# Router logits as eight more columns of two projections, and full 128-column transposes with one copy for both

## The chip, the cores and the metric

The kernel runs on one core of a Trainium2 chip. Its time is the device time of one execution in microseconds, the median of three runs. The core has five engines that work side by side and wait for each other by semaphores: PE (TensorE, matmuls and transposes, results in PSUM), ACT (ScalarE), DVE (VectorE), POOL (GpSimd, which cannot read PSUM) and SP (SyncE, which here issues transfers).

## The reference, cut to what matters

64 sequences of 125 tokens and 192 channels go through a token stage, then two attentions and two feed-forward parts, these four with a residual:

```python
h = tok(x)                                   # conv of 7 taps, pointwise, relu, pool by 2, real part of a 2D DFT, norm: 62 tokens
h = h + attn0(_layernorm(h))                 # 8 heads of 64, relative positions (a skewed second score), values of 96
h = h + ffn0(_layernorm(h))                  # 192 -> 2 x 512 -> 192, ternary weights, activations rounded to 8 bits
h = h + attn1(_layernorm(h))                 # 12 heads of 16 with 4 key heads, rotary: (... @ Wo.T)
y = _layernorm(h)
route = softmax(y @ router_w + router_b)     # 8 experts
h = h + max(route) * expert[argmax(route)](y)   # silu(y @ w1) * (y @ w2) @ w3
```

Everything is fp32, except where the code says bf16 (the rounded activations, the ranks of the router).

## The kernel before

Two sequences make a tile: 2 x 64 lanes, 62 of each 64 used, so that a tile's rows fill the 128 partitions. There are 32 tiles. Each tile goes through five groups of stages, whose names begin with t (token stage), a (first attention), f (first feed-forward), b (second attention) and r (router). They are software-pipelined: a function `overlapped` takes, for each engine, a list of pairs (late, stage), written by hand, and runs the list once a turn, each stage on the tile that lies `late` turns back. Seven turns are written out, then a loop runs the steady turns, then six more turns drain the pipeline. So one turn works on tiles of all groups, its order on each engine is that of the list, and only semaphores tie the engines together. After the turns an expert phase runs 34 steps on rows that the router has sorted by expert in DRAM (`routed`).

The names that the text needs:

- Token stage. SP loads x_tok (both sequences, 125 x 2 x 192) with one transfer. PE's t_transpose puts channels on partitions in four passes (channels 0 to 127 and 128 to 191 of each sequence); ACT copies xT_lo and, in two copies, xT_hi, then writes the middle tap of the convolution to conv_lo (line 1007) and, in two copies, to conv_hi (1011). DVE adds the other six taps, conv_lo and conv_hi in turn (1270, 1274), three pairs right behind the moments of res_b and three after qr. PE's t_dft takes hT (relu of the pooled rows) in three matmuls, t_dft_seq follows; DVE's stats_t (1255) reads the result.
- First attention. ACT's a_in and PE's a_transpose give a_xT in three ACT copies, one of which puts the upper 64 channels a second time on the other half of the partitions. a_project (c_wq, c_wk) needs a_xT. PE's a_relative gives the scores against relative positions; ACT copies them to rel_tok, SP writes them to DRAM (rel_scores) and reads them back skewed (rel_skew); PE's a_add_relative adds them to the scores, DVE takes the maximum (1334), and o (1346) are the values of the heads.
- Second attention. DVE's res_b (1413) is the residual after the feed-forward part; its moments meanvar_f go to POOL, whose stage f_scale makes var_f, neg_mean_f, rstd_f and norm_shift_f (lines 537 to 543, one column each). ACT's b_in (1104) needs norm_shift_f. PE's b_transpose, ACT's b_xT and PE's b_project (288 columns: queries, keys, values) follow, DVE's b_rotate makes rot_c and rot_s from them, and at the end of the tile b_output (192 columns) and DVE's res_m (1482) add the result to res_b.
- Router. ACT's moe_row is the normalised res_m; PE's r_transpose and ACT's two r_xT copies turn it, PE's r_route multiplies it with the router's weights c_rw, DVE's lg (1494) adds the bias; DVE finds chosen (1504), PE's r_rank counts rows by expert, DVE's place (1512) to slot_now (1521) give each row its place, and POOL scatters the rows to `routed`.

In the trace an fp32 matmul shows as two, so the timelines count twice as many as the code writes (b_output's two are x4 there).

## Time and profile before

| | |
|---|---|
| median of 3 runs | 1147.58 us (1145.1 to 1148.45) |
| span of the profiled execution | 1143.6 us, granted TensorE clock 0.989 |
| busy: PE, weight loads | 1027.4 us (90%), 782.2 us (68%) |
| busy: DVE, ACT, POOL | 823.1 (72%), 767.0 (67%), 392.9 us (34%) |
| steady turns, 100 to 850 us | PE 702.55 of 750 us busy, DVE 616.90, ACT 605.06, POOL 300.15, clock 1.00 |

The profile is of one execution, and the span runs from its first to its last instruction; the runs' times are some microseconds above it. A timeline row gives start and length in us, engine, line of the kernel, operation, what it writes from what, and, in brackets, how long the engine stood idle before it and what ended that. The chain of waits is followed back from the last instruction: at each step to whatever released it, or to the instruction before it on the same engine.

### The profile page before, as it was taken

What the parts mean: (1) busy time and instruction counts of PE and PEld (TensorE: products, weight loads), DVE (VectorE), ACT (ScalarE), POOL (GpSimd) and SP (SyncE); (2) the same over time, 40 slices, a digit from 0 to 9 for tenths busy, and PEclk for the clock granted to TensorE, in tenths of its full rate; (3) what the DMA queues carried; (4) which work ended last, traced back from release to release, by engine and by line L of the source; (5) the groups of instructions that cost most, each with busy time, mean ns of one, the idle gap of its engine ahead of it and who ended that gap; (6) DMA issues with size and microseconds to landing.
All of it is one profiled execution on the core that took longest, in us unless ns stands there. A gap on an engine that the chain in (4) does not pass through costs nothing.

```text
span 1143.6 us, 31757 instructions
## 1 busy us (share of the span) xinstructions
PE 1027.4 (90%) x9690; PEld 782.2 (68%) x9723; DVE 823.1 (72%) x2769; ACT 767.0 (67%) x2257; POOL 392.9 (34%) x1193
## 2 busy tenths in 40 slices
PE   3769989999999999999999999999999888999995
PEld 2546666766676666666766666767666677888884
DVE  2547878888888887888888888888887554555553
ACT  2447878877788878887888888878787532333331
POOL 2013333444344433333434434443344211222222
PEclk9989999999999999999999999999999999999999
DMA  6361111111111111111111111111111550122221
GB/s 228 115 174 35 35 42 40 47 40 40 40 40 40 51 47 40 49 46 41 40 40 40 40 40 40 47 40 40 40 42 41 138 175 29 54 61 59 59 58 38
DMA packets 75316, 67.29 MB, mean 59 GB/s; under 512 B 39373, under 2 KB 64752, under 8 KB 75152
## 3 DMA queue, kind: packets, MB, share of 16 engines
q1 hardware_dynamic: 65856, 51.16, 15.4%
q0 software_dynamic: 3680, 9.38, 2.3%
q10 hardware_dynamic: 5744, 6.29, 2.0%
q8 instruction: 20, 0.33, 0.1%
...
## 4 chain that ended last, share of the span: by engine, by line
PE 41%; issue 21%; DMA 11%; DVE 11%; ACT 8%; POOL 3%; SPq 3%; POOLq 1%; DVEq 0%; ACTq 0%
PE bank_a L611 23%; DMA rel_skew<-rel_scores 6%; PE bank_b L611 5%; DMA rel_scores<-rel_tok 5%; PE bank_t L611 5%; PE bank_a L614 4%; PE bank_b L614 3%; ACT a_xT L960 2%; DVE o L1346 2%; PE bank_f L611 1%; DVE res_a L1316 1%; SPq L436 1%; ACT rel_tok L960 1%; ACT f_sq L1140 1%; ACT p L1167 1%
## 5 line engine op out<-in xcount | busy, mean ns | idle before, releaser
L1270 DVE SCALAR_TENSOR_TENSOR conv_lo<-xT_lo,c_taps,conv_lo 128x248 f32<-128x248 f32 x192 | 90.3, 470 | 29.0 <-ACT conv_hi L1011 29.0
L611 PE MATMUL bank_a<-a_xT,c_wq 64*128 64x128 f32 (+1 forms) x512 | 75.2, 289 | 17.8 <-ACT a_xT L960 17.8
L1215 ACT ACTIVATE e_tanh<-bank_a 128x512 f32<-128x512 f32 x34 | 20.3, 597 | 99.8 <-PE bank_a L611 99.8
L611 PEld LDWEIGHTS bank_a<-a_xT,c_wq 64*128 64x128 f32 (+1 forms) x512 | 63.0, 192 | 29.2 <-issue 19.6
L526 POOL TENSOR_TENSOR var_y<-ssq_y,c_eps 128x1 f32<-128x1 f32 x32 | 10.6, 331 | 198.8 <-ACT f_sq L1140 198.8
L611 PE MATMUL bank_a<-e_xT,w_now 128*128 128x128 f32 x544 | 68.8, 280 | 6.9 <-DVE e_gate L1574 1.4
L611 PE MATMUL bank_a<-c_wv,a_xT 64*64 64x384 f32 (+1 forms) x512 | 74.1, 503 | 0.7 <-ACT rel_tok L960 0.7
L611 PEld LDWEIGHTS bank_a<-e_xT,w_now 128*128 128x128 f32 x544 | 63.3, 191 | 15.9 <-issue 13.2
L611 PE MATMUL bank_a<-a_xT,c_wk 64*128 64x128 f32 (+1 forms) x512 | 70.0, 283 | 0.0
L611 PE MATMUL bank_a<-c_wo,oT 128*128 128x192 f32 x384 | 67.8, 326 | 0.0
L1274 DVE SCALAR_TENSOR_TENSOR conv_hi<-xT_hi,c_taps,conv_hi 128x124 f32<-128x124 f32 x192 | 65.4, 341 | 0.0
L611 PEld LDWEIGHTS bank_a<-a_xT,c_wk 64*128 64x128 f32 (+1 forms) x512 | 63.3, 193 | 0.0
L1569 DVE COPY w_now<-w_sb 128x512 f32 x34 | 14.5, 427 | 65.8 <-PE bank_a L611 64.6
L611 PEld LDWEIGHTS bank_a<-c_wo,oT 128*128 128x128 f32 x384 | 61.6, 190 | 0.1
L960 ACT ACTIVATE vBD<-bank_b 64x48 f32<-64x48 f32 x128 | 26.4, 206 | 48.6 <-PE bank_b L611 47.5
L1072 ACT ACTIVATE p<-bank_a,max 128x62 f32<-128x62 f32 x256 | 55.2, 336 | 0.2 <-DVE max L1334 0.2
L611 PE MATMUL bank_a<-rel_skew,ident 128*128 128x496 f32 x64 | 36.0, 643 | 19.4 <-DMA rel_skew<-rel_scores 19.1
L611 PE MATMUL bank_b<-w_sb,e_y 128*128 x272 | 50.0, 327 | 2.0 <-DVE e_row L1589 2.0
L1454 DVE TENSOR_REDUCE max<-bank_b 128x8 f32<-128x496 f32 x32 | 21.6, 674 | 37.5 <-PE bank_b L611 37.5
L601 POOL TENSOR_TENSOR pool_spare<-half 128x1 f32<-128x1 f32 x34 | 6.2, 183 | 121.3 <-DVE e_row L1589 121.3
L611 PEld LDWEIGHTS bank_a<-c_wv,a_xT 64*64 64x64 f32 (+1 forms) x512 | 22.2, 133 | 37.5 <-issue 36.5
L611 PEld LDWEIGHTS bank_b<-w_sb,e_y 128*128 128x128 f32 x272 | 43.4, 190 | 2.4 <-issue 2.3
...
## 6 DMA issues: line engine op xcount, KB each, us to landing
...
```

What stands on the lines that cost most here:

```text
L436: sp.dma_start(rel_skew[TP * b:TP * b + TP, :, :, :].rearrange("p a h s -> p (a h) s"), bass.AP(rel_dram.tensor, b * TP * 2 * RW + T - 1, ...
L611: return nc.tensor.matmul(dst, lhsT, rhs, start=start, stop=stop)
L614: return nc.tensor.transpose(dst, src, ident[0:src.shape[0], 0:src.shape[0]] if idn is None else idn)
L960: return nc.scalar.activation(dst, src, ACT.Copy)
L1072: last = nc.scalar.activation(p0[:, h, 0:T], pa1[:, h * T:(h + 1) * T], ACT.Exp, bias=max0[:, h:h + 1])
L1140: nc.scalar.activation(f_sq[:, :], f_y[:, :], ACT.Square, accum_out=ssq["y"][:, :]).then_inc(var_ready["y"], 1)
L1215: nc.scalar.activation(e_tanh[:, :], pa0[:, :], ACT.Tanh, scale=0.5).then_inc(e_tanhr, 1)
L1270: c.mark(v.scalar_tensor_tensor(conv_lo[:, :, :], xT_lo[:, :, k:k + PAIRS], c_taps[:, 0, k:k + 1], conv_lo[:, :, :], ALU.mult, ALU.add))
L1274: ins = v.scalar_tensor_tensor(conv_hi[:, :], xT_hi[:, k:k + PAIRS], c_taps[:, 1, k:k + 1], conv_hi[:, :], ALU.mult, ALU.add)
L1346: last = v.tensor_tensor(o0[:, :, :].rearrange("p (h a) d -> p h a d", a=2)[:, :, h2, :], heads[h2][:, :, 0:DV], inv0[:, h2, :].unsqueeze( ...
L1454: c.mark(v.tensor_reduce(max1[:, 0:2 * REP], outer, axis=AX.X, op=ALU.max, negate=True))
L1569: v.tensor_copy(w1_now[:, :], weights_of(e, 0)).then_inc(e_lo_set, 1)
```

## The change

Router logits. The layer norm ahead of the router is affine in res_m, so with router weights whose columns are centred (rw_centred) the logits are rstd_b times (res_b + attention output) times these weights, plus the bias. The attention's share is eight more columns of b_output, whose weights (Wo times rw_centred) PE makes once, in fold_router. The share of res_b is eight more columns of b_project, which works on the normalised b_in, and so has to be multiplied by the deviation of res_b: a new POOL operation deviation_f in f_scale, ahead of norm_shift_f, and a new DVE operation in b_rotate. res_b and res_m become 200 columns wide. r_transpose, r_route and ACT's r_xT copies go; r_rank moves behind b_output and into another PSUM bank.

Transposes. Where the second transpose of 192 channels took 64 columns, it now takes channels 64 to 191, so that the upper 64 lie on the upper partitions and one ACT copy of 128 x 256 serves. This holds for a_xT (three copies become one), e_xT of the expert phase, b_xT, f_xqT, oT1, qT1 (two become one), xT_hi and the middle tap of conv_hi (two become one), and t_transpose (four passes become three); hT takes one copy more, and t_dft two matmuls instead of three. x_tok is loaded by two transfers, one for each group of channels.

The core of the diff (left out: declarations, slices renamed, the same merging of copies elsewhere, tables and weights prepared on the host):

```diff
-                sp.dma_start(x_tok[:, :, :], src.rearrange("b s c -> s b c")).then_inc(x_loaded, 16)
+                for at, part in ((slice(0, 2 * P), slice(0, P)), (slice(2 * P, 2 * D), slice(P, D))):
+                    sp.dma_start(x_tok[:, at].rearrange("s (b c) -> s b c", b=2),
+                                 src[:, :, part].rearrange("b s c -> s b c")).then_inc(x_loaded, 16)
...
+            sp.dma_start(c_wo1_back[:, :, :], wo1_back).then_inc(w_b, 16)
...
                     pool.wait_ge(var_eps[k], 3 * m + 3)
+                    if k == "f":
+                        pool.tensor_tensor(out=deviation[:, :], in0=var[k][:, :], in1=rstd[k][:, :],
+                                           op=ALU.mult).then_inc(deviation_ready, 1)
                     pool.tensor_tensor(out=shift[k][:, :], in0=neg_mean[k][:, :], in1=rstd[k][:, :],
                                        op=ALU.mult).then_inc(shift_ready[k], 1)
...
                 pool.wait_ge(r_slot, m + 1)
                 pool.wait_ge(r_row, m + 1)
+                pool.wait_ge(b_out, m + 1)
                 pool.wait_ge(b_kept, m + 1)
...
                 xpose(dst[:, 0:P], src[:, 0:P])
-                xpose(dst[0:KB, P:2 * P], src[:, P:D]).then_inc(sig, 1)
+                xpose(dst[:, P:2 * P], src[:, KB:D]).then_inc(sig, 1)
...
+            def fold_router():
+
+                pe.wait_ge(w_b, LOADS_B)
+                pe.wait_ge(wtern, 2)
+                for i, cols in enumerate((slice(0, P), slice(KB, D))):
+                    for kt in range(KT):
+                        last = mm(pb1[:, i * NE:(i + 1) * NE], c_wo1_back[:, kt, cols], rw_centred[:, kt, :],
+                                  start=kt == 0, stop=kt == KT - 1)
+                last.then_inc(setup_pe, 1)
...
                 for b in range(2):
-                    xpose(pt[:, b * SEQ:(b + 1) * SEQ], x_tok[:, b, 0:P])
-                for b in range(2):
-                    last = xpose(pt[0:KB, (2 + b) * SEQ:(3 + b) * SEQ], x_tok[:, b, P:D])
-                last.then_inc(t_xpose, 1)
+                    xpose(pt[:, b * SEQ:(b + 1) * SEQ], x_tok[:, b * P:(b + 1) * P])
+                xpose(pt[:, 2 * SEQ:3 * SEQ], x_tok[:, 2 * P:2 * D]).then_inc(t_xpose, 1)
...
                 pe.wait_ge(t_h, m + 1)
                 mm(pt[:, 0:D], hT[:, 0:2, :].rearrange("p b s -> p (b s)"), c_dft[:, 0, :], stop=False)
-                for b in range(2):
-                    mm(pt[b * TP:(b + 1) * TP, 0:D], hT[:, 2, :], c_dft[:, 1 + b, :], start=False).then_inc(t_z, 1)
+                mm(pt[:, 0:D], hT[:, 2:4, :].rearrange("p b s -> p (b s)"), c_dft[:, 1, :], start=False).then_inc(t_z, 1)
...
-                    last = mm(pb0[:, 0:QKV1], b_xT[:, kt, :], c_wqkv1[:, kt, :], start=kt == 0, stop=kt == KT - 1)
+                    last = mm(pb0[:, 0:QKV1 + NE], b_xT[:, kt, :], c_wqkv1[:, kt, :], start=kt == 0, stop=kt == KT - 1)
...
-                    last = mm(pb0[:, 0:D], oT1[:, kt, :], c_wo1[:, kt, :], start=kt == 0, stop=kt == KT - 1)
+                    last = mm(pb0[:, 0:D + NE], oT1[:, kt, :], c_wo1[:, kt, :], start=kt == 0, stop=kt == KT - 1)
...
-            def r_transpose(m):
-                fill_before("r_transpose", m)
-                pe.wait_ge(b_out, m + 1)
-                ahead = m + R_BEHIND + 1
-                pe.wait_ge(a_v1r, min(ahead, TILES) if isinstance(m, int) else ahead)
-                xpose_rows(pa0, moe_now, r_xpose)
-
-            def r_route(m):
-                fill_before("r_route", m)
-                pe.wait_ge(r_xTr, m + 1)
-                for kt in range(KT):
-                    last = mm(pa0[:, LG:LG + NE], r_xT[:, kt, :], c_rw[:, kt, :], start=kt == 0, stop=kt == KT - 1)
-                last.then_inc(r_l, 1)
...
             def r_rank(m):
                 fill_before("r_rank", m)
                 pe.wait_ge(r_onehot, m + 1)
-                mm(pa0[:, RK:RK + NE + 1], c_tri16[:, :], chosen[:, :])
-                mm(pa0[:, TT:TT + NE + 1], ones16[:, :], chosen[:, :]).then_inc(r_ranked, 1)
+                mm(pb1[:, RK:RK + NE + 1], c_tri16[:, :], chosen[:, :])
+                mm(pb1[:, TT:TT + NE + 1], ones16[:, :], chosen[:, :]).then_inc(r_ranked, 1)
...
             overlapped(pe, (
                 (3, a_project), (5, b_transpose), (4, a_output), (5, b_project), (3, a_relative), (2, t_pointwise),
                 (5, b_transpose_qk), (3, a_project_v), (4, f_transpose_x), (5, b_scores), (4, f_project_up),
-                (4, f_project_gate), (3, a_scores), (6, r_transpose), (3, a_add_relative), (2, t_dft), (6, r_route),
+                (4, f_project_gate), (3, a_scores), (3, a_add_relative), (2, t_dft),
                 (5, b_probs_transpose), (2, t_dft_seq), (3, a_probs_transpose), (5, b_values), (3, a_values),
-                (5, b_transpose_o), (6, r_rank), (4, f_transpose_y), (1, t_transpose), (5, b_output),
+                (5, b_transpose_o), (4, f_transpose_y), (1, t_transpose), (5, b_output), (6, r_rank),
                 (3, a_transpose_heads), (2, a_transpose), (4, f_down)))
             fill_bank(33)
 
...
-                for b in range(2):
-                    last = copy(xT_hi[b * KB:(b + 1) * KB, HALO:HALO + SEQ], pt[0:KB, (2 + b) * SEQ:(3 + b) * SEQ])
-                last.then_inc(t_xT, 1)
+                copy(xT_hi[:, HALO:HALO + SEQ], pt[:, 2 * SEQ:3 * SEQ]).then_inc(t_xT, 1)
...
-                for b in range(2):
-                    r = slice(b * KB, (b + 1) * KB)
-                    last = nc.scalar.activation(conv_hi[r, :], pt[0:KB, (2 + b) * SEQ:(2 + b) * SEQ + PAIRS],
-                                                ACT.Identity, scale=tap[r, 1, :], bias=bias[r, 1, :])
-                last.then_inc(t_mtap, 1)
+                nc.scalar.activation(conv_hi[:, :], pt[:, 2 * SEQ:2 * SEQ + PAIRS],
+                                     ACT.Identity, scale=tap[:, 1, :], bias=bias[:, 1, :]).then_inc(t_mtap, 1)
...
                 nc.scalar.activation(hT[:, 0:2, 0:T], pooled[:, 0:2, :], ACT.Relu, bias=c_bpw[:, 0:1])
-                nc.scalar.activation(hT[:, 2, 0:T], pooled[:, 2, :], ACT.Relu, bias=c_bpw[:, 1:2]).then_inc(t_h, 1)
+                for b in range(2):
+                    r = slice(b * KB, (b + 1) * KB)
+                    last = nc.scalar.activation(hT[r, 2 + b, 0:T], pooled[r, 2, :], ACT.Relu, bias=c_bpw[r, 1:2])
+                last.then_inc(t_h, 1)
...
             def a_copy_x(m):
                 act.wait_ge(a_xpose, m + 1)
-                copy(a_xT[:, 0, :], pa0[:, 0:P])
-                copy(a_xT[0:KB, 1, :], pa0[0:KB, P:2 * P])
-                copy(a_xT[KB:P, 1, :], pa0[0:KB, P:2 * P]).then_inc(a_xTr, 1)
+                copy_rows(a_xT, pa0, a_xTr)
...
-            def r_copy_x(m):
-                act.wait_ge(r_xpose, m + 1)
-                copy_rows(r_xT, pa0, r_xTr)
...
                 dve.wait_ge(wtern, 1)
+                dve.wait_ge(setup_pe, 3)
+                v.scalar_tensor_tensor(rw_centred[:, :, :], pb1[:, 0:NE].unsqueeze(1).broadcast_to([P, KT, NE]), -1.0 / D,
+                                       c_rw[:, :, :], ALU.mult, ALU.add).then_inc(wtern, 1)
...
+                dve.wait_ge(deviation_ready, m + 1)
+                c.mark(v.tensor_scalar(res_b[:, D:D + NE], pb0[:, QKV1:QKV1 + NE], deviation[:, :], None, ALU.mult))
                 c.mark(v.tensor_tensor(rot_c[:, :, :], qk, c_rope[:, 0:1, :].broadcast_to([P, n, HD]), ALU.mult))
-                c.mark(v.tensor_tensor(rot_s[:, :, 0:hd], qk[:, :, hd:HD],
-                                       c_rope[:, 1:2, 0:hd].broadcast_to([P, n, hd]), ALU.mult))
-                c.link(v.tensor_tensor(rot_s[:, :, hd:HD], qk[:, :, 0:hd],
-                                       c_rope[:, 1:2, hd:HD].broadcast_to([P, n, hd]), ALU.mult))
+                halves = qk.rearrange("p h (a d) -> p h a d", a=2)
+                c.link(v.tensor_tensor(rot_s[:, :, :].rearrange("p h (a d) -> p h a d", a=2), halves[:, :, ::-1, :],
+                                       c_rope[:, 1:2, :].broadcast_to([P, n, HD]).rearrange("p h (a d) -> p h a d", a=2), ALU.mult))
...
-                v.tensor_tensor(res_m[:, :], res_b[:, :], pb0[:, 0:D], ALU.add).then_inc(b_yread, 1)
+                v.tensor_tensor(res_m[:, :], res_b[:, :], pb0[:, 0:D + NE], ALU.add).then_inc(b_yread, 1)
...
-                dve.wait_ge(r_l, m + 1)
-                c.link(v.tensor_tensor(lg[:, :], pa0[:, LG:LG + NE], c_rb[:, :], ALU.add))
+                dve.wait_ge(shift_ready["b"], m + 1)
+                c.link(v.scalar_tensor_tensor(lg[:, :], res_m[:, D:D + NE], rstd["b"][:, :], c_rb[:, :], ALU.mult, ALU.add))
```

The order on the engines. Names are those of the kernel, with digits left out. POOL at the end of a turn, from the scatter of the router's rows to the scaling of res_b, before:

```order
L580 TENSOR_TENSOR pool_spare<-half 128x1
L581 DMA routed<-moe_row,slot_now 38016x386
L537 TENSOR_TENSOR var_f<-meanvar_f,c_eps 128x1
L538 TENSOR_TENSOR neg_mean_f<-meanvar_f,c_eps 128x1
L541 TENSOR_TENSOR rstd_f<-var_f,half 128x1
L543 TENSOR_TENSOR norm_shift_f<-neg_mean_f,rstd_f 128x1
```

and after:

```order
L591 TENSOR_TENSOR pool_spare<-half 128x1
L592 DMA routed<-moe_row,slot_now 38016x386
L544 TENSOR_TENSOR var_f<-meanvar_f,c_eps 128x1
L545 TENSOR_TENSOR neg_mean_f<-meanvar_f,c_eps 128x1
L548 TENSOR_TENSOR rstd_f<-var_f,half 128x1
L551 TENSOR_TENSOR deviation_f<-var_f,rstd_f 128x1
L553 TENSOR_TENSOR norm_shift_f<-neg_mean_f,rstd_f 128x1
```

One operation more stands between rstd_f and norm_shift_f.

ACT between the copies of the first attention's input (a_xT) and b_in, before:

```order
L960 ACTIVATE a_xT<-bank_a 128x128
L960 ACTIVATE a_xT<-bank_a 64x128 x2
L1007 ACTIVATE conv_lo<-bank_t,c_taps 128x248
L1011 ACTIVATE conv_hi<-bank_t,c_taps 64x124 x2
L960 ACTIVATE oT<-bank_a 128x512
L1104 ACTIVATE b_in<-res_b,norm_shift_f,rstd_f 128x192
```

and after:

```order
L969 ACTIVATE a_xT<-bank_a 128x256
L1013 ACTIVATE conv_lo<-bank_t,c_taps 128x248
L1015 ACTIVATE conv_hi<-bank_t,c_taps 128x124
L969 ACTIVATE oT<-bank_a 128x512
L1108 ACTIVATE b_in<-res_b,norm_shift_f,rstd_f 128x192
```

a_xT and conv_hi (the middle tap) each come down to one instruction ahead of b_in.

PE at the end of a turn, from the transposes of the second attention's output (o) on, before:

```order
L614 MATMUL bank_b<-ident,o 128x128
L614 MATMUL bank_b<-ident,o 64x128
L611 MATMUL bank_a<-chosen,c_tri 128x9
L611 MATMUL bank_a<-chosen,ones 128x9
L614 MATMUL bank_f<-ident,f_yq 128x128 x4
L655 ISA
L614 MATMUL bank_t<-ident,x_tok 128x125 x2
L614 MATMUL bank_t<-ident,x_tok 64x125 x2
L611 MATMUL bank_b<-c_wo,oT 128x192 x2
```

and after:

```order
L625 MATMUL bank_b<-ident,o 128x128 x2
L625 MATMUL bank_f<-ident,f_yq 128x128 x4
L681 ISA
L625 MATMUL bank_t<-ident,x_tok 128x125 x3
L622 MATMUL bank_b<-c_wo,oT 128x200 x2
L622 MATMUL bank_b<-chosen,c_tri 128x9
L622 MATMUL bank_b<-chosen,ones 128x9
```

The two matmuls of the ranks (chosen) stand behind b_output (c_wo, now 200 columns), and x_tok takes three transposes.

## Rows read from the trace of the kernel before

**Rows 1.** The page's busy times, PE and its weight loads first:

```profile
PE 1027.4 (90%) x9690; PEld 782.2 (68%) x9723; DVE 823.1 (72%) x2769; ACT 767.0 (67%) x2257; POOL 392.9 (34%) x1193
```

**Rows 2.** Timeline of DVE, first and last of 24 steady maxima; start, length, engine, line, operation:

```profile
190.50 0.68 DVE L1334 TENSOR_REDUCE max<-bank_a 128x8 f32<-128x496 f32 x1
...
812.49 0.68 DVE L1334 TENSOR_REDUCE max<-bank_a 128x8 f32<-128x496 f32 x1 [0.77 <-PE bank_a L611]
```

**Rows 3.** Chain of waits, 500 to 556 us, DRAM write and read back; start, length, what:

```profile
534.25 2.60 DMA rel_scores<-rel_tok
...
537.50 3.86 DMA rel_skew<-rel_scores
```

**Rows 4.** Instructions by line and form, ACT, 100 to 850 us; busy, mean ns, idle before:

```profile
L1104 ACT ACTIVATE b_in<-res_b,norm_shift_f,rstd_f 128x192 f32<-128x192 f32 x27 | 14.8, 547 | 17.4 <-POOL norm_shift_f L543 17.3
```

**Rows 5.** Timeline of PE, 517.5 to 528.6 us:

```profile
521.60 0.90 PE L611 MATMUL bank_b<-c_wo,oT 128*128 128x192 f32 x4
...
524.93 1.15 PE L611 MATMUL bank_a<-a_xT,c_wq 128*128 128x128 f32 x8 [0.55 <-ACT a_xT L960]
...
527.80 0.27 PE L611 MATMUL bank_a<-a_xT,c_wk 64*128 64x128 f32 x1
528.16 0.43 PE L614 MATMUL bank_b<-ident,b_in 128*128 128x128 f32 x2
```

**Rows 6.** Timeline of ACT, 515 to 535 us:

```profile
524.08 0.71 ACT L960 ACTIVATE a_xT<-bank_a 128x128 f32<-128x128 f32 x3
...
525.28 0.90 ACT L1011 ACTIVATE conv_hi<-bank_t,c_taps 64x124 f32<-64x124 f32 x2
...
527.49 0.55 ACT L1104 ACTIVATE b_in<-res_b,norm_shift_f,rstd_f 128x192 f32<-128x192 f32 x1 [0.69 <-POOL norm_shift_f L543]
```

**Rows 7.** Timeline of DVE, 515 to 528 us, moments of res_b and the steps of conv:

```profile
525.85 0.18 DVE L1257 BATCH_NORM_AGGREGATE meanvar_f<-stats_f 128x2 f32<-128x6 f32 x1
...
526.28 0.48 DVE L1270 SCALAR_TENSOR_TENSOR conv_lo<-xT_lo,c_taps,conv_lo 128x248 f32<-128x248 f32 x1 [0.25 <-ACT conv_hi L1011]
526.67 0.34 DVE L1274 SCALAR_TENSOR_TENSOR conv_hi<-xT_hi,c_taps,conv_hi 128x124 f32<-128x124 f32 x1
526.93 0.47 DVE L1270 SCALAR_TENSOR_TENSOR conv_lo<-xT_lo,c_taps,conv_lo 128x248 f32<-128x248 f32 x1
...
527.58 0.47 DVE L1270 SCALAR_TENSOR_TENSOR conv_lo<-xT_lo,c_taps,conv_lo 128x248 f32<-128x248 f32 x1
527.96 0.34 DVE L1274 SCALAR_TENSOR_TENSOR conv_hi<-xT_hi,c_taps,conv_hi 128x124 f32<-128x124 f32 x1
```

**Rows 8.** Timeline of POOL, 514 to 532 us:

```profile
526.12 0.18 POOL L537 TENSOR_TENSOR var_f<-meanvar_f,c_eps 128x1 f32<-128x1 f32 x1 [0.65 <-DVE meanvar_f L1257]
526.26 0.18 POOL L538 TENSOR_TENSOR neg_mean_f<-meanvar_f,c_eps 128x1 f32<-128x1 f32 x1
526.52 0.67 POOL L541 TENSOR_TENSOR rstd_f<-var_f,half 128x1 f32<-128x1 f32 x1
527.26 0.19 POOL L543 TENSOR_TENSOR norm_shift_f<-neg_mean_f,rstd_f 128x1 f32<-128x1 f32 x1
527.71 0.39 POOL L537 TENSOR_TENSOR var_b<-meanvar_b,c_eps 128x1 f32<-128x1 f32 x1 [0.25 <-issue]
528.05 0.30 POOL L538 TENSOR_TENSOR neg_mean_b<-meanvar_b,c_eps 128x1 f32<-128x1 f32 x1
```

**Rows 9.** Timeline of DVE, 515 to 528 us, single operations:

```profile
517.87 0.16 DVE L1373 TENSOR_TENSOR qscale_y<-inv_unit_y,rstd_y 128x1 f32<-128x1 f32 x1
518.13 0.37 DVE L1255 BATCH_NORM_STATS2 stats_t<-bank_t 128x6 f32<-128x192 f32 x1
...
522.58 0.15 DVE L1512 TENSOR_TENSOR place<-filled,bank_a 128x9 f32<-128x9 f32 x1
```

**Rows 10.** Timeline of SP, 18 to 30 us:

```profile
22.42 0.34 SPq L383 DMA_DIRECT2D x_tok<-in_x  x1
```

**Rows 11.** Timeline of DVE, 951 to 952 us:

```profile
951.32 0.17 DVE L1494 TENSOR_TENSOR lg<-bank_a,c_rb 128x8 f32<-128x8 f32 x1 [4.72 <-PE bank_a L611]
```

159 lines of the change are left out of this document (81 added, 78 removed).

## The prediction

> **What bounds the kernel now.** I read the page's busy shares first, then the chain of waits over two turns of the loop, then the timelines of the engines at the places where that chain changes hands. PE is busy 90% of the span [rows 1], which suggests that PE work is the price of everything. The chain says otherwise. A turn of the steady loop takes 27.04 us (23 turns between the two maxima of [rows 2]), and it is a closed ring: DVE's maximum of the first attention, DVE's dense stretch up to the moments of res_b, four small POOL operations, ACT's b_in, PE's b_transpose with a_output, b_project and a_relative behind it, ACT's rel_tok, the DRAM write of rel_scores (2.60) and the skewed read back (3.86 in this turn) [rows 3], PE's a_add_relative, and DVE's maximum again. From turn to turn every segment repeats to a few hundredths, but for the read back and the first DVE segment.
>
> The link that matters is POOL to ACT to PE. ACT stands idle ahead of b_in for 17.4 us in 27 turns, nearly all put down to POOL's norm_shift_f [rows 4]. PE waits there too: a_project's last matmul starts at 527.80, and there pairs of matmuls follow each other by 0.11, so the next could start near 527.91, but b_transpose starts at 528.16 [rows 5], when b_in (527.49 to 528.04) [rows 6] is done. So PE has 0.25 us to spare there in every turn, and whatever makes PE or ACT faster between o and b_transpose only lengthens that wait.
>
> **What it saves.** PE loses, per turn, the r_transpose and r_route passes, two of six t_dft passes and one of four x_tok transposes; by the distance of their starts to the next ones this is about 1.1 us. ACT loses some 1.7 us of copies: two of three a_xT copies (three take 0.71), one of two conv_hi (two take 0.90) [rows 6], one xT_hi, both r_xT and one of each merged pair, against one hT more. On the ring these are worth nothing: a_xT gives its wait of 0.55 [rows 5] to PE, which then waits longer for b_in; r_transpose lies ahead of a_add_relative, under the read back; the other transposes and copies end ahead of something later. One saving is on the ring: in twelve of 24 steady turns PE's t_dft_seq ends last ahead of stats_t. In the turn shown stats_t starts 0.26 after qscale_y [rows 9]; an independent operation could follow 0.11 after (var_f to neg_mean_f on POOL take 0.14). So up to 0.15 in every second turn, **-0.08** a turn.
>
> **What it adds on the ring, term by term.**
> (a) deviation_f, a POOL operation ahead of norm_shift_f, which b_in waits for. A free POOL operation holds its successor 0.14 (var_f 526.12, neg_mean_f 526.26) [rows 8].
> (b) An effect that the diff doesn't name. DVE's conv_lo and conv_hi steps come right behind the moments of res_b, and POOL's chain runs beside them. Side by side [rows 7, 8]: a POOL operation issued while such a step runs ends 0.05 behind the end of the step. var_b ends at 528.10, the conv_lo ahead of it at 528.05; neg_mean_b 528.35, conv_hi 528.30; norm_shift_f 527.45, conv_lo 527.40; and the longer rstd_f ends 0.43 behind the conv_lo that ends at 526.76. Today var_f and neg_mean_f escape, because DVE's first conv_lo waits 0.25 for ACT's conv_hi copies and starts at 526.28, behind both [rows 7, 8]. Those copies end at 526.18 [rows 6]. With one a_xT copy (0.3 less) and one conv_hi copy (0.45 less) they end near 525.4, before the moments do, and conv_lo starts about 0.08 ahead of the moments' end (526.03), as independent DVE work does behind an aggregate. Then, counted from the moments' end with today's spacing of the steps (0.39 and 0.26 in turn) [rows 7], they end at 0.39, 0.65, 1.04, 1.30, 1.69 and 1.95; var_f ends at 0.44, neg_mean_f at 0.70, rstd_f at 1.04 + 0.43 = 1.47, deviation_f at 1.74, norm_shift_f at 2.00. Today norm_shift_f ends at 1.42. So (a) and (b) together: **+0.58** a turn. Bounds: +0.14, if conv starts no earlier or costs nothing; +0.85, if one more step has to pass.
>
> The Trainium skill (SBUF — State Buffer, "Who interferes with whom") states what would stand behind this: VectorE and GpSimd share a port pair, a VectorE instruction with two SBUF inputs contends with a GpSimd instruction that reads SBUF, and the second to issue blocks until the first is done. The trace agrees (the 0.05 above). By that rule the change turns var_f and neg_mean_f from the first to issue into the second, which is the same +0.58; without it the term would be +0.14.
>
> (c) b_project, 288 to 296 columns: four passes take 1.06 from start to start of the next group, so 0.03. (d) lg as a scalar-tensor-tensor and res_m 8 columns wider: 0.02. (e) r_rank behind b_output. DVE's place follows o at 522.58 [rows 9]. b_output's four passes start at 521.60 [rows 5], the last of them about 0.6 later, and the two r_rank passes then end near 522.5. That is just in time: 0 to 0.1, I take 0.03. Queued behind place on DVE are res_m and res_b, on the ring. deviation's user, a DVE operation of 8 columns in b_rotate (some 0.2), is balanced by rot_s, two operations made one; DVE waits for PE before its next hand-over.
>
> Sum a turn: 0.58 + 0.03 + 0.02 + 0.03 - 0.08 = **+0.58**. It acts in tiles 3 to 28, where conv steps lie beside POOL's chain: 26 x 0.58 = 15.1 us. In tiles 0 to 2 conv starts late, while the first stages still fill; 0.14 each, **+0.4**.
>
> **Ends.** Prologue: SP issues one transfer per 0.43 to 0.47 us up to x_tok of the second tile at 22.42 [rows 10], and PE waits for that. A second half of x_tok for tiles 0 and 1 and wo1_back put three issues ahead of its end: +1.35, less about 0.55 of transposes and copies saved behind it, +0.2 for the centred router weights on DVE: **+0.9** (0 to 1.6). fold_router's eight narrow passes, under 1 us, fall into PE's wait for the first rel_scores. Tail: in tiles 30 and 31 there is little other PE work, so place waits for r_rank behind b_output by about 0.7 and 0.6, and deviation adds 0.14 twice; the last tile's logits (lg at 951.32 after 4.72 of idle DVE [rows 11]) no longer go through scatter, copy, transposes and passes: -1.2. Together **+0.4** (-1 to +1.5). In the expert phase (34 steps, DVE and PE in turn) only e_xT's copies change, which nothing waits for: 0.
>
> Total: 15.1 + 0.4 + 0.9 + 0.4 = +16.8 us. The profiled span is 1143.6, so 1160.4; the median of the runs lies 4.0 above that span, so about **1164.5**.
>
> **Rivals.**
> R1, faster: PE is the bound after all. Its 1.1 us in 27 turns give 30 us, 1118; if only a_xT's 0.3 counts, 8 us, 1139.5. For it: PE's 90%. Against it: the 0.25 ahead of b_transpose, the idle time ahead of b_in, and segments that don't vary. Chance 0.12. The Trainium skill (Perfetto Trace Analysis, "Identifying the Most-Contended Engine") says that matmul busy share is no measure of nearness to the limit and points to the weight loads' share instead; here that is 68% [rows 1], against PE as the bound.
> R2, no change: deviation hides, and the savings at stats_t and the last logits pay for the ends. It needs POOL not to be the last to arrive at b_in; 1148, within 0.3% (3.4 us, about what a measurement of this kernel can tell from no change). Chance 0.12.
> R3, slower by less: conv does not hold POOL, or starts no earlier, and only 0.14 counts. Per turn 0.14 + 0.03 + 0.02 + 0.03 - 0.08 = 0.14, times 26 is 3.6, with 0.4, 0.9 and 0.4: +5.3, 1153. Chance 0.16; a quarter of it within 0.3%.
> R4, slower by more: place waits for r_rank in every turn. It decides once r_rank ends later than o, which by (e) is near; each 0.3 is 8 us, 1173. Chance 0.05.
> My forecast has 0.55; its own range is 1158 to 1171. The range reaches down to R2 and R3, 1147 to 1171, and leaves out R1, R4 and the low part of R2. Faster 0.12; same 0.12 + 0.04 = 0.16; slower 0.55 + 0.12 + 0.05 = 0.72.
>
> **What would show it.** In the profile after: ACT's idle time ahead of b_in grows from 0.69 in the turn shown to about 1.2 or more; norm_shift_f ends near 2.0 behind the moments of res_b; var_f and neg_mean_f last 0.3 to 0.4 instead of 0.18; the first conv_lo no longer waits for conv_hi; PE's wait moves from a_xT to b_in; a steady turn takes about 27.6. If var_f stays at 0.18 though conv_lo starts ahead of it, R3 holds. If the turn is shorter than 27.04 with the read back at its old length, the ring was read wrongly. A read back that changes by 0.2 a turn would move the time by 5 us and would be neither.

## The result and the profile after

| | before | after |
|---|---|---|
| median of the runs | 1147.59 us (4 runs, 1145.1 to 1148.45) | 1159.93 us (4 runs, 1157.63 to 1161.39) |
| ratio, 95% interval | | 1.0107 [1.0081, 1.0133] |
| span of the profiled execution | 1143.6 us, clock 0.989 | 1155.6 us, clock 0.986 |
| steady turn, mean of 23 | 27.04 us | 27.48 us |

The change makes the kernel slower by 12.3 us; the forecast was 16.9 slower. Among the runs further down, one execution of the kernel before (1914.4 us) and one of slots_tap_slower (1569.0 us) took far longer than all others, and the ratios leave them out. The engines' work did shrink, as the page's busy times of after show beside [rows 1]:

```profile
PE 993.4 (86%) x9414; PEld 774.2 (67%) x9447; DVE 835.2 (72%) x2772; ACT 712.5 (62%) x1901; POOL 398.9 (35%) x1219
```

PE does 34 us less and ACT 54.5 us less, and the kernel takes longer. The place is the one that the prediction named. Timeline of POOL after (start, length, engine, line, operation), which answers to [rows 8]:

```profile
530.27 0.33 POOL L544 TENSOR_TENSOR var_f<-meanvar_f,c_eps 128x1 f32<-128x1 f32 x1 [0.63 <-DVE meanvar_f L1258]
530.55 0.30 POOL L545 TENSOR_TENSOR neg_mean_f<-meanvar_f,c_eps 128x1 f32<-128x1 f32 x1
530.93 0.69 POOL L548 TENSOR_TENSOR rstd_f<-var_f,half 128x1 f32<-128x1 f32 x1
531.70 0.19 POOL L551 TENSOR_TENSOR deviation_f<-var_f,rstd_f 128x1 f32<-128x1 f32 x1
531.85 0.30 POOL L553 TENSOR_TENSOR norm_shift_f<-neg_mean_f,rstd_f 128x1 f32<-128x1 f32 x1
```

Timeline of DVE after, the same stretch, which answers to [rows 7]:

```profile
530.00 0.18 DVE L1258 BATCH_NORM_AGGREGATE meanvar_f<-stats_f 128x2 f32<-128x6 f32 x1
...
530.09 0.46 DVE L1271 SCALAR_TENSOR_TENSOR conv_lo<-xT_lo,c_taps,conv_lo 128x248 f32<-128x248 f32 x1
530.47 0.34 DVE L1275 SCALAR_TENSOR_TENSOR conv_hi<-xT_hi,c_taps,conv_hi 128x124 f32<-128x124 f32 x1
...
531.76 0.34 DVE L1275 SCALAR_TENSOR_TENSOR conv_hi<-xT_hi,c_taps,conv_hi 128x124 f32<-128x124 f32 x1
```

The first conv_lo waits for nothing now and starts 0.09 ahead of the end of the moments (530.18); before it started 0.25 behind it. var_f ends at 530.60, the conv_lo at 530.55; neg_mean_f at 530.85, conv_hi at 530.81; norm_shift_f at 532.15, conv_hi at 532.10. norm_shift_f ends 1.97 to 1.99 behind the moments (forecast 2.00, before 1.42) in every one of tiles 0 to 28. Timeline of ACT after, against [rows 6]: all copies done early, then 2.44 of waiting.

```profile
528.07 0.38 ACT L969 ACTIVATE a_xT<-bank_a 128x256 f32<-128x256 f32 x1
...
528.80 0.46 ACT L1015 ACTIVATE conv_hi<-bank_t,c_taps 128x124 f32<-128x124 f32 x1
...
532.18 0.55 ACT L1108 ACTIVATE b_in<-res_b,norm_shift_f,rstd_f 128x192 f32<-128x192 f32 x1 [2.44 <-POOL norm_shift_f L553]
```

Instructions by line and form after, 100 to 850 us (busy, mean ns, idle time before and what ended it). ACT's wait ahead of b_in was 17.4 us [rows 4]. PE, which waited 0.55 a turn for a_xT [rows 5], now waits for b_in (last line; the line of the same group before follows by itself):

```profile
L1108 ACT ACTIVATE b_in<-res_b,norm_shift_f,rstd_f 128x192 f32<-128x192 f32 x27 | 14.8, 547 | 64.8 <-POOL norm_shift_f L553 64.8
...
L622 PE MATMUL bank_a<-a_xT,c_wq 128*128 128x128 f32 x216 | 31.1, 287 | 5.9 <-ACT a_xT L969 5.6
...
L625 PE MATMUL bank_b<-ident,b_in 128*128 128x128 f32 x54 | 11.7, 299 | 29.3 <-ACT b_in L1108 29.3
```

```profile
L614 PE MATMUL bank_b<-ident,b_in 128*128 128x128 f32 x27 | 8.8, 326 | 2.4
```

Timeline of DVE after, the two maxima that answer to [rows 2]:

```profile
189.06 0.68 DVE L1335 TENSOR_REDUCE max<-bank_a 128x8 f32<-128x496 f32 x1
...
821.18 0.67 DVE L1335 TENSOR_REDUCE max<-bank_a 128x8 f32<-128x496 f32 x1
```

The 23 turns between them, cut at the hand-overs of the ring (means from the timelines of both kernels, us):

| segment of the ring | before | after | moved | forecast |
|---|---|---|---|---|
| maximum to stats_t | 3.03 | 3.09 | +0.06 | -0.08 |
| stats_t to res_m (o, place) | 5.42 | 5.41 | -0.01 | +0.03 |
| res_m to res_b (moments_b) | 1.45 | 1.44 | -0.01 | +0.02 |
| res_b to the end of norm_shift_f | 2.45 | 3.00 | +0.55 | +0.58 |
| to b_transpose | 0.72 | 0.70 | -0.02 | 0 |
| to a_relative (b_project) | 3.29 | 3.31 | +0.02 | +0.03 |
| to the end of the DRAM write | 5.40 | 5.41 | +0.01 | 0 |
| skewed read back | 4.16 | 3.97 | -0.19 | 0 |
| a_add_relative to maximum | 1.13 | 1.14 | +0.01 | 0 |

Put together: the first of these maxima comes 1.44 earlier than before, the 23 turns add 10.13, the next three turns 1.90 (the maximum of tile 31 is 10.59 late), the drain to the expert phase 2.12, and the last but one write of the output, which takes 2.35 where it took 3.02, gives 0.7 back; 12.0 between the spans.

### The profile page after: what moved, and what is told of

Read it like the earlier page. It is cut to its first block, busy times and chain, and to the rows that moved or that the text cites. A ratio compares the mean times of both kernels' runs of the same rounds, so it can differ in the third digit from the quotient of the medians.

```text
span 1155.6 us, 30975 instructions
## 1 busy us (share of the span) xinstructions
PE 993.4 (86%) x9414; PEld 774.2 (67%) x9447; DVE 835.2 (72%) x2772; ACT 712.5 (62%) x1901; POOL 398.9 (35%) x1219
## 4 chain that ended last, share of the span: by engine, by line
PE 30%; issue 24%; DVE 17%; ACT 9%; POOL 9%; DMA 6%; SPq 2%; POOLq 1%; DVEq 1%; ACTq 0%
PE bank_a L622 15%; PE bank_b L622 6%; PE bank_t L622 4%; DMA rel_skew<-rel_scores 3%; PE bank_b L625 3%; DMA rel_scores<-rel_tok 2%; POOL rstd_f L548 2%; DVE o L1347 2%; PE bank_f L622 2%; ACT p L1171 2%; ACT b_in L1108 1%; ACT f_sq L1144 1%; ACT f_tanh L1140 1%; DVE stats_t L1256 1%; POOL rstd_y L519 1%
## 5 line engine op out<-in xcount | busy, mean ns | idle before, releaser
L533 POOL TENSOR_TENSOR var_y<-ssq_y,c_eps 128x1 f32<-128x1 f32 x32 | 14.5, 454 | 205.6 <-ACT f_sq L1144 205.6
L1108 ACT ACTIVATE b_in<-res_b,norm_shift_f,rstd_f 128x192 f32<-128x192 f32 x32 | 17.5, 547 | 78.5 <-POOL norm_shift_f L553 78.5
```

Source lines behind the costliest of these rows:

```text
L1108: nc.scalar.activation(dst, src, ACT.Identity, scale=rstd[k][:, :], bias=shift[k][:, :]).then_inc(done, 1)
```

## The experiments

The theory: POOL's short chain closes the ring, it is held by DVE's conv steps, and deviation_f adds its own length; PE's and ACT's savings fall into the wait that this makes. Rivals: only deviation's own time counts (R3); r_rank behind b_output does it (R4); PE is the bound (R1). Ratios are to the kernel before, measured on the same chip in the same runs, with 95% intervals.

**1. deviation_f behind norm_shift_f.**

```diff
+                    pool.tensor_tensor(out=shift[k][:, :], in0=neg_mean[k][:, :], in1=rstd[k][:, :],
+                                       op=ALU.mult).then_inc(shift_ready[k], 1)
                     if k == "f":
                         pool.tensor_tensor(out=deviation[:, :], in0=var[k][:, :], in1=rstd[k][:, :],
                                            op=ALU.mult).then_inc(deviation_ready, 1)
-                    pool.tensor_tensor(out=shift[k][:, :], in0=neg_mean[k][:, :], in1=rstd[k][:, :],
-                                       op=ALU.mult).then_inc(shift_ready[k], 1)
```

> The changed kernel with one edit: deviation_f stands behind norm_shift_f on POOL, so b_in no longer waits for it. Theory (a POOL operation issued beside a conv step ends with that step): norm_shift_f takes deviation_f's place and ends 0.05 behind the third conv_lo, 1.72 to 1.74 after the moments of res_b instead of 1.97; 0.25 in each of 29 tiles with conv and 0.14 in three without, -7.7 us, about 1152. Rival (a POOL operation costs only its own 0.14): -4.5 us, about 1155.5. Rival (POOL is not on the ring): 1160.

Measured: 1151.07 (10 runs), ratio 1.0025 [1.0005, 1.0045]; norm_shift_f ends 1.72 behind the moments, a turn takes 27.28. Timeline of POOL in this kernel (the moments end at 556.22, the third conv_lo at 557.88):

```profile
556.98 0.69 POOL L548 TENSOR_TENSOR rstd_f<-var_f,half 128x1 f32<-128x1 f32 x1
557.75 0.19 POOL L550 TENSOR_TENSOR norm_shift_f<-neg_mean_f,rstd_f 128x1 f32<-128x1 f32 x1
557.89 0.30 POOL L553 TENSOR_TENSOR deviation_f<-var_f,rstd_f 128x1 f32<-128x1 f32 x1
```

Two operations exchanged win back some 9 us of the 12: 0.8% by the ratios, give or take 0.3%. The 0.25 in 29 tiles accounts for 7.

**2. The kernel before with an unread deviation ahead of norm_shift_f.**

```diff
+                    if k == "f":
+                        pool.tensor_tensor(out=deviation[:, :], in0=var[k][:, :], in1=rstd[k][:, :], op=ALU.mult)
                     pool.tensor_tensor(out=shift[k][:, :], in0=neg_mean[k][:, :], in1=rstd[k][:, :],
                                        op=ALU.mult).then_inc(shift_ready[k], 1)
```

> The kernel before the change with one operation more: POOL computes deviation_f ahead of norm_shift_f and nobody reads it. Theory: it is issued while the second conv_lo runs and ends with it at 1.42, norm_shift_f passes one more step and ends at 1.68 instead of 1.42; 0.26 in 26 tiles and 0.14 in the others, +7.5 us, about 1155. Rival (own time only): +0.14 x 32, 1152. Rival (hidden): 1147.6.

Measured: 1154.43, ratio 1.0068 [1.0043, 1.0092]. Instructions of POOL by form, 100 to 850 us, in this kernel:

```profile
L546 POOL TENSOR_TENSOR norm_shift_f<-neg_mean_f,rstd_f 128x1 f32<-128x1 f32 x27 | 8.0, 297 | 0.0
...
L538 POOL TENSOR_TENSOR var_f<-meanvar_f,c_eps 128x1 f32<-128x1 f32 x27 | 4.9, 181 | 19.1 <-DVE meanvar_f L1260 19.0
```

One operation of one column, with no reader, costs 0.7%. It doesn't cost its 0.14 but 0.25 (norm_shift_f ends at 1.67 instead of 1.42), since norm_shift_f is pushed into the next conv step and takes 297 ns instead of 192. In tiles 29 to 31, which have no conv steps beside POOL's chain, it costs just the 0.14 (1.47 against 1.33). The size of the 0.7% is less sure: in this profile the 23 turns add 4.0, and 4.7 are added ahead of the maximum of tile 5, where the edit accounts for about 1.1.

**3 and 4. conv_lo started later by useless copies.** ACT makes three copies of the middle tap into an unread tensor, two of 128 x 124 and one of a single column (tap_slow), or three of 128 x 124 (tap_slower):

```diff
+                for i, cols in enumerate((PAIRS, PAIRS, PAIRS)):
+                    nc.scalar.activation(tap_spare[:, i, 0:cols], pt[:, 2 * SEQ:2 * SEQ + cols],
+                                         ACT.Identity, scale=tap[:, 1, :], bias=bias[:, 1, :])
                 nc.scalar.activation(conv_hi[:, :], pt[:, 2 * SEQ:2 * SEQ + PAIRS],
```

> The changed kernel with more work: ACT makes three useless copies (two of 128x124, one of 128x1, into a spare tile) ahead of conv_hi's middle tap, so that DVE's first conv_lo starts about 0.25 behind the moments of res_b, as before the change, not 0.08 ahead of their end. Theory: var_f and neg_mean_f come first again and last 0.18, rstd_f ends at about 1.15, deviation_f at 1.41, norm_shift_f at 1.67 instead of 1.97; -0.30 in 29 tiles, -8.7 us, about 1151, though ACT does 1 us more in every turn. Rival (the early conv steps cost POOL nothing): 1160 or slower. Rival (ACT's copies are on the ring): about 1 us a turn more, 1185.

> The changed kernel with three useless ACT copies of 128x124 (into a spare tile) ahead of conv_hi's middle tap, 0.25 us more than in the run with two and a small one, where conv_lo began 0.11 behind the moments and caught neg_mean_f, and norm_shift_f ended at 1.92. Theory: conv_lo starts near 0.45, var_f and neg_mean_f last 0.18, rstd_f 0.57, norm_shift_f ends at about 1.64 instead of the changed kernel's 1.97; -0.33 in 29 tiles, -9 us, about 1150.5, with 1.3 us more work for ACT in every turn. Rival (the start of the conv steps doesn't matter): 1160 or slower.

tap_slow missed its aim: conv_lo started at 0.11, not at 0.25. At 0.11 var_f is through (0.18) but neg_mean_f is caught (0.40), norm_shift_f ends at 1.92, and the time is 1155.61, ratio 1.0072 [1.0051, 1.0094]. tap_slower reached 0.22, near that aim, though its own expectation was 0.45: norm_shift_f ends at 1.65, a turn takes 27.15, the time is 1154.08, ratio 1.0033 [1.0003, 1.0063], 3.6 over the expectation; in its profile the maximum of tile 5 comes 4.9 later than in after. Instructions of POOL by form, 100 to 850 us, in tap_slower:

```profile
L549 POOL TENSOR_TENSOR rstd_f<-var_f,half 128x1 f32<-128x1 f32 x27 | 17.0, 629 | 2.1
...
L545 POOL TENSOR_TENSOR var_f<-meanvar_f,c_eps 128x1 f32<-128x1 f32 x27 | 4.9, 183 | 18.3 <-DVE meanvar_f L1262 18.3
L546 POOL TENSOR_TENSOR neg_mean_f<-meanvar_f,c_eps 128x1 f32<-128x1 f32 x27 | 4.9, 183 | 0.0
```

With 1.15 us of useless ACT copies in every turn (31.0 us busy in 27 turns) the kernel is faster than without. That refutes R3: the start of conv alone moves norm_shift_f by 0.32.

**5. Other DVE work in the same place.** deviation_f behind norm_shift_f as in 1, and two reductions of 128 x 512, which have one input, ahead of the first conv_lo:

```diff
                 ch["t"].stage("conv1", m)
+                if not isinstance(m, int) or m > 2:
+                    for i in range(2):
+                        v.tensor_reduce(red_spare[:, i:i + 1], c_gout[:, :], axis=AX.X, op=ALU.max)
```

> The changed kernel with deviation_f behind norm_shift_f and, in steady turns, two useless DVE reductions of a constant (128x512, one SBUF input) ahead of the first conv_lo. DVE is then as busy beside POOL's chain as before, but with operations that have one SBUF input instead of two. Theory (it is the second SBUF input that holds POOL): var_f and neg_mean_f last 0.18, rstd_f 0.55, norm_shift_f ends at about 1.33 behind the moments, as in the tiles without conv. Rival (any busy DVE holds POOL): var_f 0.3 or more, norm_shift_f at 1.7 or later. The time is no test: conv comes 1.3 later, res_f with it, and norm_shift_a then holds up f_in: 1150 to 1175.

Timelines of DVE and of POOL in this kernel:

```profile
535.42 0.18 DVE L1259 BATCH_NORM_AGGREGATE meanvar_f<-stats_f 128x2 f32<-128x6 f32 x1
...
535.51 1.25 DVE L1287 TENSOR_REDUCE red_spare<-c_gout 128x1 f32<-128x512 f32 x2
536.68 0.47 DVE L1272 SCALAR_TENSOR_TENSOR conv_lo<-xT_lo,c_taps,conv_lo 128x248 f32<-128x248 f32 x1
```

```profile
535.69 0.18 POOL L545 TENSOR_TENSOR var_f<-meanvar_f,c_eps 128x1 f32<-128x1 f32 x1 [0.66 <-DVE meanvar_f L1259]
535.83 0.18 POOL L546 TENSOR_TENSOR neg_mean_f<-meanvar_f,c_eps 128x1 f32<-128x1 f32 x1
536.09 0.57 POOL L549 TENSOR_TENSOR rstd_f<-var_f,half 128x1 f32<-128x1 f32 x1
536.73 0.46 POOL L551 TENSOR_TENSOR norm_shift_f<-neg_mean_f,rstd_f 128x1 f32<-128x1 f32 x1
```

DVE is just as busy as in after, but three POOL operations run freely (0.18, 0.18, 0.57); the fourth starts behind the start of a conv_lo and ends 0.04 behind its end. So it is not a busy DVE that holds POOL, it is the kind of step. The reductions also differ from the conv steps in operation and in what they write, one column. The trace of the kernel before shows the same operation with one of its two tensors in PSUM (bank_t; c_gamma and both tensors of a conv step lie in SBUF) and 192 columns written. Its timelines of DVE and of POOL:

```profile
518.75 0.42 DVE L1308 SCALAR_TENSOR_TENSOR res_a<-bank_t,meanvar_t,c_gamma 128x192 f32<-128x192 f32 x1
```

```profile
518.79 0.19 POOL L498 TENSOR_TENSOR var_t<-meanvar_t,c_eps 128x1 f32<-128x1 f32 x1 [1.64 <-DVE meanvar_t L1257]
```

var_t starts beside it in all 32 tiles, lasts 0.18 to 0.19 and ends 0.18 ahead of its end. So what holds POOL is the second tensor that DVE reads from SBUF. The Trainium skill (SBUF — State Buffer, "Who interferes with whom") states that a VectorE instruction with at most one SBUF input, outside the two-port performance modes, doesn't contend with GpSimd, and that one with two contends with a GpSimd instruction that reads SBUF. Both halves agree with these rows. The kernel as a whole was slower, one execution of 1167.53: the later conv steps delay norm_shift_a, ACT's f_in waits for it (12.7 us between 100 and 850 us, none in after), and from the start of the first copy of rel_tok to the end of the second it is 2.05 instead of 1.48. That the end was to be at 1.33 was wrong: the first conv_lo starts 0.05 ahead of norm_shift_f, which ends at 1.60.

**6. r_rank ahead again** (in the changed kernel, in another bank, ahead of f_yq's transposes):

```diff
-                (5, b_transpose_o), (4, f_transpose_y), (1, t_transpose), (5, b_output), (6, r_rank),
+                (5, b_transpose_o), (6, r_rank), (4, f_transpose_y), (1, t_transpose), (5, b_output),
```

> The changed kernel with r_rank back ahead of f_yq's transposes, in the PSUM bank that it had before. Theory: in the loop place follows o as closely as with r_rank behind b_output (no wait on PE in either), so the turns stay; only in the last turns, tiles 30 and 31, place comes 0.6 to 0.7 earlier: 1158.5 of about 1160. Rival (r_rank behind b_output delays place in every turn): 0.1 a turn or more, 1157 or less.

Measured: one execution, 1163.25. The segment with place and res_m is 5.41 with it and without it: R4 has no share in the ring. In the drain it has one. Timeline of DVE in after, tile 29, then the same in this kernel:

```profile
931.50 0.22 DVE L1496 SCALAR_TENSOR_TENSOR lg<-res_m,rstd_b,c_rb 128x8 f32<-128x8 f32 x1
...
938.60 0.17 DVE L1514 TENSOR_TENSOR place<-filled,bank_b 128x9 f32<-128x9 f32 x1 [4.07 <-PE bank_b L622]
```

```profile
938.22 0.22 DVE L1498 SCALAR_TENSOR_TENSOR lg<-res_m,rstd_b,c_rb 128x8 f32<-128x8 f32 x1
...
941.82 0.17 DVE L1516 TENSOR_TENSOR place<-filled,bank_a 128x9 f32<-128x9 f32 x1 [0.57 <-PE bank_a L622]
```

From lg to place it is 7.10 in after and 3.60 here (before: 4.08). From the maximum of tile 31 to the expert phase that leaves 1.6 less than in after. The whole execution was still longer than after's profile (expected were 1158.5), since its maximum of tile 5 came 6.4 later; that is one execution against another.

**7 to 12. Shortening the ring elsewhere.** If PE's and ACT's savings are hidden only because POOL's chain closes the ring, they must appear once the ring is shortened there. The DVE work between o and res_m contains three small operations of the router (slot_now, moe_row) that nothing on the ring needs. The reordering puts them behind the moments of res_b, and POOL's scatter behind f_scale:

```diff
+            def r_slots_row(m):
                 dve.wait_ge(r_read, m + 1)
...
-                (4, f_residual), (1, t_convolve_1), (2, a_bias_q), (1, t_convolve_2), (3, a_residual), (4, b_rotate),
+                (4, f_residual), (6, r_slots_row), (1, t_convolve_1), (2, a_bias_q), (1, t_convolve_2), (3, a_residual), (4, b_rotate),
...
-                (1, t_inv_sqrt), (3, f_dequant_y), (1, t_scale), (5, r_scatter), (3, f_scale)))
+                (1, t_inv_sqrt), (3, f_dequant_y), (1, t_scale), (3, f_scale), (5, r_scatter)))
```

On the changed kernel with deviation_f behind (slots_split, and once more as slots_split_b), on the changed kernel as it stands (slots_only), on the kernel before (before_slots_split, where r_rank goes to its place behind b_output too):

> The changed kernel with deviation_f behind norm_shift_f, and with the last four of r_slots' operations on DVE (slot_now and the row's token and probability) moved behind the moments of res_b, where POOL is at work; POOL's scatter goes behind f_scale. Theory: res_m and res_b come 0.3 earlier behind o, and these small operations lie where conv held POOL, so that conv_lo starts 0.27 behind the moments, var_f and neg_mean_f are free, norm_shift_f ends at 1.44 instead of 1.97; together -0.83 a turn, under the 1.0 that PE has to spare ahead of b_transpose; 26 turns, -21.6 us, about 1138, faster than both kernels. Rival (POOL is not on the ring, only its own time counts): 1150 or more. Rival (another wait takes over at once, such as norm_shift_a ahead of f_in, which has 0.38 to spare): 1145 to 1150.

> The kernel before the change with the reordering alone: r_slots' last four operations on DVE behind the moments of res_b, POOL's scatter behind f_scale, and for that r_rank behind b_output in another PSUM bank, as in the change. Three a_xT copies, r_transpose and r_route stay. Theory: the way over b_in gets 0.45 shorter, but here PE has only 0.25 to spare ahead of b_transpose, so a_xT and a_project take over: -0.25 x 26 = -6.5 us, about 1140.5, with no idle PE ahead of b_transpose; the reordered version of the changed kernel stays 6 us faster, which is then what the merged a_xT copies give. Rival (the reordering alone gives all): 1134 to 1136.

> The changed kernel with the reordering alone: the row of the router's slots moves behind the moments of res_b on DVE, the scatter behind f_scale on POOL, and deviation_f stays ahead of norm_shift_f. It is the fourth corner of a square: change without or with the reordering, kernel before without or with it. Theory (waits of a ring): norm_shift_f ends 0.14 to 0.27 later than in the variant with deviation_f behind it (1.50 behind the moments' start of the hold, so 1.64 to 1.77), which over 26 tiles is 3.6 to 7 us: about 1139. Rival (the second hold is where the gain of that variant lay, the reordering itself being worth nothing, as in the kernel before): about 1151.

> The fastest variant so far (deviation_f behind norm_shift_f, slots' row behind the moments of res_b, scatter behind f_scale), once more, beside its two neighbours: ratio to the kernel before 0.985 to 0.992, about 1134 to 1138. If it comes out near 1149, its earlier time was a chance of the first turns.

And one part of the change alone on the reordered kernel before (left out: a_transpose's second transpose, which takes channels 64 to 191 here too, and the weights' rows to match):

```diff
-                copy(a_xT[:, 0, :], pa0[:, 0:P])
-                copy(a_xT[0:KB, 1, :], pa0[0:KB, P:2 * P])
-                copy(a_xT[KB:P, 1, :], pa0[0:KB, P:2 * P]).then_inc(a_xTr, 1)
+                copy(a_xT[:, :, :].rearrange("p a b -> p (a b)"), pa0[:, 0:2 * P]).then_inc(a_xTr, 1)
```

> The kernel before with the reordering (as in before_slots_split) and one single part of the change: a_transpose's second transpose takes channels 64 to 191, and one copy of 128 x 256 makes a_xT. Theory: in the reordered kernel before, PE's a_project, behind its wait of 0.55 for a_xT, is what ends last ahead of b_transpose (b_transpose starts 0.43 later than b_in would let it). One copy takes 0.33 off the wait for a_xT, the conv steps come 0.33 earlier and hold rstd_f by some 0.1, which still ends in time; a turn gets 0.29 to 0.33 shorter, some 8 us over 26 tiles: 1141 (ratio 0.992 to 0.994), where the same part alone was worth nothing by the profile of the kernel before. Rival: PE's work ahead of b_transpose isn't the limit, and the time stays at 1149 (ratio 1.000).

And the fastest with tap_slower's three useless copies on top:

> The fastest variant so far plus three useless ACT copies of 128 x 124 ahead of the last middle tap, so that DVE's conv_lo starts at about 0.65 to 0.70 behind the end of the moments of res_b instead of 0.33. By the theory (POOL's operations are held by conv steps) rstd_f falls from 0.72 to 0.55 and norm_shift_f ends at 1.31 to 1.36 instead of 1.50; PE's idle time ahead of b_transpose is only 0.18, so the turn gains 0.14 to 0.18 at most: 3.6 to 4.5 us, about 1130. Rival: the later conv steps make norm_shift_a late for f_in (0.21 to spare) or PE's a_project binds first; then 1134 or more.

| kernel | median, us | ratio to before | turn | o to res_m | norm_shift_f ends |
|---|---|---|---|---|---|
| before | 1144.14 to 1148.46 | 1 | 27.04 | 0.89 | 1.42 |
| before + reordering (before_slots_split) | 1148.95 | 0.9996 [0.9972, 1.0021] | 26.83 | 0.42 | 1.31 |
| the same, a_xT in one copy (before_slots_axT) | 1139.24 | 0.9931 [0.9904, 0.9958] | 26.51 | 0.42 | 1.50 |
| after | 1159.93 | 1.0107 [1.0081, 1.0133] | 27.48 | 0.89 | 1.97 |
| after + reordering (slots_only) | 1141.63 | 0.9972 [0.9949, 0.9994] | 26.64 | 0.42 | 1.75 |
| the same, deviation_f behind (slots_split, slots_split_b) | 1133.97, 1130.83 | 0.9889 [0.9854, 0.9923], 0.9875 [0.9842, 0.9907] | 26.43, 26.46 | 0.42 | 1.50 |
| the same, three useless copies (slots_tap_slower) | 1139.86 | 0.9961 [0.9934, 0.9988] | 26.67 | 0.42 | 1.48 |

The medians come from different chips and times, between which the kernel before itself moves by 4 us, so it is the ratios that compare. slots_only is 2.6 over its expectation of 1139; slots_split is 4 under its 1138, though norm_shift_f ends at 1.50 and not at the 1.44 expected.

The kernel before gains nothing from the reordering, against the expectation of 1140.5. PE by form, 100 to 850 us, in before_slots_split:

```profile
L611 PE MATMUL bank_a<-a_xT,c_wq 128*128 128x128 f32 x224 | 32.3, 287 | 15.2 <-ACT a_xT L958 15.2
L614 PE MATMUL bank_b<-ident,b_in 128*128 128x128 f32 x28 | 9.2, 329 | 0.0
```

b_in comes 0.58 earlier in the turn, but b_transpose finds PE busy: no idle time is left ahead of it, and it starts 1.10 after b_in instead of 0.68. What binds there is a_project, behind its wait of 0.55 for a_xT. The turn is still 0.22 shorter; that was given back in the last turns (the tile 31 maximum is 3.9 ahead of before's, the start of the expert phase 2.9 behind). There place waits behind b_output, as in 6, by 0.5, 1.8, 1.4 and 0.7 longer than before in tiles 28 to 31; that this makes all of the loss wasn't tested. Merging only the a_xT copies takes the wait away (the same group in before_slots_axT):

```profile
L611 PE MATMUL bank_a<-a_xT,c_wq 128*128 128x128 f32 x224 | 32.3, 287 | 6.0 <-ACT a_xT L959 5.6
L614 PE MATMUL bank_b<-ident,b_in 128*128 128x128 f32 x28 | 9.1, 325 | 0.3
```

and is worth 0.65% by the two ratios, give or take 0.4%, or 7.5 us (9.7 by the two medians, each on its own chip; expected 8). Where POOL closes the ring the same part should be worth nothing, since PE would only wait longer for b_in; no run has it alone in the kernel before.

How much of the change's savings comes out is bounded by this. before_slots_axT and slots_split both have norm_shift_f ending at 1.50, and their turns are 26.51 and 26.43 or 26.46, with read backs 0.16 to 0.21 shorter in the latter two: in the turn, PE's and ACT's other savings don't show. And with the reordering the change as it stands is no longer slower, but not clearly faster either (0.9972 against 0.9996, each give or take 0.0025).

In slots_split PE's wait for b_in, 29.3 us in after, is down to 4.6, as the same view shows:

```profile
L625 PE MATMUL bank_b<-ident,b_in 128*128 128x128 f32 x56 | 12.2, 299 | 4.6 <-ACT b_in L1108 4.4
```

That is 0.16 a turn, so PE and POOL arrive nearly together, and the next gain has to shorten both. slots_tap_slower shows the other side: the useless copies free rstd_f (0.55 instead of 0.72), but norm_shift_f now meets the conv_hi step behind the conv_lo that starts at 0.69, and ends at 1.48, and ACT reaches f_in late because norm_shift_a is late (from the start of the first rel_tok to the end of the second it is 1.70, not 1.48). Its expectation of 1130 failed, by the rival that stood beside it.

## Why the prediction held, step by step, and where it didn't

- **The ring and its closing link: right.** What PE and ACT save is off the ring; ACT waits 47 us longer ahead of b_in in 27 turns, of which the longer chain makes 15 (27 x 0.55) and the savings the rest. R1 falls by that, and runs 7 to 12 show where part of it would have been right: with the ring shortened elsewhere the merged a_xT copies come out, the other savings don't show in the turn. R2 falls with run 2, where deviation_f alone makes the kernel slower.
- **(a) and (b), +0.58 a turn: right, +0.55**, and each half was taken apart by itself. deviation_f costs 0.25 in after (run 1), more than its 0.14, because what stands behind it waits for one more conv step; the early conv steps cost the other 0.3 (run 4). R3 is refuted. One of the three pairs that the prediction read as held was not: norm_shift_f lasts 0.19 in [rows 8], as long as a free one, and its end 0.05 behind conv_lo comes from rstd_f, which was held.
- **(c) +0.03: +0.02. (d) and (e), +0.05: -0.02 together.** r_rank ends in time in steady turns, and place waits for nothing.
- **The saving at stats_t, -0.08: missed, +0.06.** The forecast took the twelve turns that t_dft_seq ended and left out what comes next in them. In those that still go without a wait for POOL stats_t does start sooner, 2.80 to 2.87 behind the maximum instead of 2.92. But in the others POOL's quant_step_y ends last, with stats_t at 3.14 in both kernels, and these went from twelve to twenty of the 24. Timeline of DVE after, one of these turns:

```profile
546.72 0.68 DVE L1335 TENSOR_REDUCE max<-bank_a 128x8 f32<-128x496 f32 x1 [0.24 <-PE bank_a L622]
...
549.34 0.21 DVE L1372 TENSOR_SCALAR quant_unit_y<-amax_y,quant_step_y 128x1 f32<-128x1 f32 x1 [0.30 <-POOL quant_step_y L521]
...
549.86 0.36 DVE L1256 BATCH_NORM_STATS2 stats_t<-bank_t 128x6 f32<-128x192 f32 x1
```

  In both kernels this wait stands in every turn whose read back took 4.08 or less, and in none where it took 4.11 or more: a maximum that comes early waits for POOL. A short read back is partly given back there.
- **Read back: the reservation of the prediction's last paragraph came true**, -0.19 a turn, 4.4 us over 23 turns. It and the miss at stats_t go together: with twelve turns that wait for POOL, as before, stats_t would have stood at about 2.98 (half at 3.14, half at 2.82) and not at 3.09, so the short read backs took off about 0.08 net, and without them the turn would have been some 0.52 longer, not 0.44. That is an estimate from the turns shown. In the variants the read back's mean lies anywhere from 3.75 to 4.10; what sets it wasn't tested.
- **The ends: missed in both.** Prologue and tiles 0 to 3 were to add 0.9 + 0.4 + 0.58, the maximum at [rows 2] came 1.44 earlier instead. x_tok in two transfers cost what was said (PE's transposes of tile 1 start at 28.02 instead of 26.79), but then the second write of rel_scores, beside which the weights' loads still run, landed after 5.0 us where it had taken 7.7 (nearly all others take 2.6; that the loads hold it up wasn't tested). In tiles 0 to 2 norm_shift_f ends 0.61 to 0.63 later, not 0.14: there too conv now starts 0.08 ahead of the moments' end. Variants that leave the transfers of the first turns alone put this maximum anywhere from 187.7 to 195.4, so this term can't be settled by a profile each. The tail was to add 0.4 and added 2.1: place's way behind lg grew by 3.0 in tile 29 and 1.9 in tile 30, where the forecast had 0.7 and 0.6 in tiles 30 and 31; the last logits gave back 3.0, not 1.2.

So the forecast's mechanism and its largest term stand; it came out 4.6 too high through the short read backs (4.4) and the first turns (3.3), against the missed saving at stats_t (0.14 x 23 = 3.2, most of it the other side of the short read backs) and the tail (1.7) on the other side; the remaining 1.8 is spread over terms of a few hundredths a turn and the one write at the end. That the first turns and the tail, both missed, partly cancel is luck.
